# Weight transforms of a spectral transformer layer: column halves, another division between VectorE and GpSimd, and a later split of the inverse table

### What does this kernel compute?

```python
fft = lambda a: jnp.fft.fft(a, axis=-1)
x_hat = fft(x)
q = x @ Wq
k = fft(x @ Wk)
v = fft(x @ Wv)
attn = jnp.cumsum(jnp.conj(fft(q)) * k * v, axis=-2)
x_hat = x_hat + attn
source = x @ Ws
source_f = fft(source)
target = fft(x @ Wt)
t_args = jnp.conj(source_f) * x_hat
tr = jnp.concatenate([t_args.real, t_args.imag], axis=-1)
h = jax.nn.relu(tr @ W1 + b1) @ W2 + b2
x_hat = x_hat + target * h_complex - source_f * t_args   # h_complex: the halves of h
y = jnp.real(jnp.fft.ifft(x_hat, axis=-1))
# then layer norm, the FP4 feed-forward block, RMS norm, layer norm
```

### What was edited?

The first two weights are loaded, folded and split in two column halves, each with semaphore counts of its own; TensorE waits for the second half only ahead of the third row block. For these two weights VectorE makes sums, differences and all remainders. For the other three, VectorE makes the sum and both remainders, and GpSimd only the difference, which it begins when the sum is done. ScalarE and VectorE take the results of a weight out of PSUM before they split the weight two places on. The load of the inverse DFT table comes behind the weights' loads, and its split is in stage A of the first tile.

```diff
+            return [slice(c * HALF, (c + 1) * HALF) for c in range(2)] if w < 2 else [slice(0, D)]   # pieces(w)
@@ sync engine: loads
             sp.dma_start(raw(0)[:, 0:KH], dft).then_inc(ld_dft, 16)
-            sp.dma_start(raw(1), wT[0]).then_inc(ld_w[1], 16)
-            sp.dma_start(raw(2), wT[1]).then_inc(ld_w[2], 16)
-            sp.dma_start(praw[:, 0].rearrange("q h n -> q (h n)"), idft).then_inc(ld_idft, 16)
+            for w in range(2):
+                left_cols, right_cols = pieces(w)
+                sp.dma_start(raw(1 + w)[:, :, left_cols], wT[w][:, :, left_cols]).then_inc(ld_w[1 + w], 16)
+                sp.dma_start(raw(1 + w)[:, :, right_cols], wT[w][:, :, right_cols]).then_inc(ld_right[w], 16)
...
+            sp.dma_start(praw[:, 0].rearrange("q h n -> q (h n)"), idft).then_inc(ld_idft, 16)
@@ GpSimd
             def weight_dif(w):
                 r = raw(raw_of[w])
-                pool.wait_ge(ld_w[raw_of[w]], 16 * (1 + raw_of[:w].count(raw_of[w])))
-                if w >= 2:
-                    pool.wait_ge(w_lo[1], w - 1)
+                pool.wait_ge(w_sum, pieces_before(w + 1))
+                pool.wait_ge(w_lo[1], pieces_before(w - 1))
                 nc.gpsimd.tensor_tensor(wraw(w, 1), r[:, 0:2], r[:, 2:4], ALU.subtract).then_inc(w_dif, 1)
-            weight_dif(0)
-            for w in range(1, len(WEIGHTS)):
+            for w in range(2, len(WEIGHTS)):
                 weight_dif(w)
-                pool.wait_ge(w_hi, 2 * w + 2)
-                nc.gpsimd.tensor_tensor(wbuf(w)[:, 1, 2:4], wraw(w, 1), wbuf(w)[:, 0, 2:4].bitcast(F32), ALU.subtract
-                                        ).then_inc(w_lo[1], 1)
@@ ScalarE
             weight_hi(0)
+            weight_hi(1)
             for w in range(len(WEIGHTS)):
-                if w + 1 < len(WEIGHTS):
-                    weight_hi(w + 1)
-                    if w == 0:
-                        act.wait_ge(ld_idft, 16)
-                        nc.scalar.activation(arena[:, SLOT_IDFT], praw[:, 0], ACT.Copy).then_inc(i_hi, 1)
...
                 spectral_hi(w)
+                if w + 2 < len(WEIGHTS):
+                    weight_hi(w + 2)
...
+                            if (t, p) == (0, 0):
+                                act.wait_ge(ld_idft, 16)
+                                nc.scalar.activation(arena[:, SLOT_IDFT], praw[:, 0], ACT.Copy).then_inc(i_hi, 1)
@@ VectorE
-            weight_sum(0)
-            weight_lo(0, 0)
-            weight_lo(0, 1)
+            for w in range(2):
+                for i in range(2):
+                    weight_folded(w, i, 0)
+                    weight_folded(w, i, 1)
+                    weight_lo(w, i, 0)
+                    weight_lo(w, i, 1)
             for w in range(len(WEIGHTS)):
-                if w + 1 < len(WEIGHTS):
-                    weight_sum(w + 1)
-                    weight_lo(w + 1, 0)
-                if w == 0:
-                    dve.wait_ge(i_hi, 1)
-                    tt(arena[:, SLOT_IDFT + 1], praw[:, 0], arena[:, SLOT_IDFT].bitcast(F32), ALU.subtract).then_inc(i_lo, 1)
+                if w + 2 < len(WEIGHTS):
+                    weight_folded(w + 2, 0, 0)
...
                 spectral_lo(w)
+                if w + 2 < len(WEIGHTS):
+                    weight_lo(w + 2, 0, 0)
+                    weight_lo(w + 2, 0, 1)
...
+                if (t, p) == (0, 0):
+                    dve.wait_ge(i_hi, 1)
+                    tt(arena[:, SLOT_IDFT + 1], praw[:, 0], arena[:, SLOT_IDFT].bitcast(F32), ALU.subtract).then_inc(i_lo, 1)
@@ TensorE
-                        if k == 0:
-                            pe.wait_ge(w_lo[p], w + 1)
+                        if k == 0 or (k == KH and w < 2):
+                            pe.wait_ge(w_lo[p], pieces_before(w) + 1 + k // KH * (w < 2))
```

More of the change, by code:

```diff
@@ L292, in build @@
         ld_w = [sem(f"ld_w{i}") for i in range(3)]
+        ld_right = [sem(f"ld_right{i}") for i in range(2)]
         ld_stage, ld_u, ld_g, ld_res = sem("ld_stage"), sem("ld_u"), sem("ld_g"), sem("ld_res")
@@ L388, in build, with pieces, pieces_before @@
         raw_of = [1, 2, 0, 1, 0]
+        def pieces(w):
+            return [slice(c * HALF, (c + 1) * HALF) for c in range(2)] if w < 2 else [slice(0, D)]
+        def pieces_before(w):
+            return sum(len(pieces(v)) for v in range(w))
         def raw(i):
@@ L413, in _ @@
             sp.dma_start(raw(0), wT[2]).then_inc(ld_w[0], 16)
-            sp.wait_ge(w_sum, 1)
-            sp.wait_ge(w_dif, 1)
+            sp.wait_ge(w_sum, pieces_before(1))
+            sp.wait_ge(w_dif, pieces_before(1))
             sp.dma_start(raw(1), wT[3]).then_inc(ld_w[1], 16)
-            sp.wait_ge(w_sum, 2)
-            sp.wait_ge(w_dif, 2)
+            sp.wait_ge(w_sum, pieces_before(2))
+            sp.wait_ge(w_dif, pieces_before(2))
             sp.dma_start(stage[:, :], xT[0]).then_inc(ld_stage, 16)
-            sp.wait_ge(w_sum, 3)
-            sp.wait_ge(w_dif, 3)
+            sp.wait_ge(w_sum, pieces_before(3))
+            sp.wait_ge(w_dif, pieces_before(3))
             sp.dma_start(raw(0), wT[4]).then_inc(ld_w[0], 16)
+            sp.dma_start(praw[:, 0].rearrange("q h n -> q (h n)"), idft).then_inc(ld_idft, 16)
             def spill(t):
@@ L646, in weight_hi @@
             def weight_hi(w):
[L647 to L651, removed]
+                for i, cols in enumerate(pieces(w)):
+                    for p in range(2):
+                        act.wait_ge(w_dif if p else w_sum, pieces_before(w) + i + 1)
+                        if w >= 2:
+                            act.wait_ge(wf_mm, KT * (w - 1))
+                        nc.scalar.activation(wbuf(w)[:, 0, 2 * p:2 * p + 2, cols], wraw(w, p)[:, :, cols], ACT.Copy
+                                             ).then_inc(w_hi, 1)
             def spectral_hi(w):
@@ L659, in _ @@
             weight_hi(0)
+            weight_hi(1)
             for w in range(len(WEIGHTS)):
-                if w + 1 < len(WEIGHTS):
-                    weight_hi(w + 1)
-                    if w == 0:
-                        act.wait_ge(ld_idft, 16)
-                        nc.scalar.activation(arena[:, SLOT_IDFT], praw[:, 0], ACT.Copy).then_inc(i_hi, 1)
[L666 to L669, removed]
+                if w + 1 == len(WEIGHTS):
                     act.wait_ge(ld_stage, 16)
@@ L674, in _ @@
                 spectral_hi(w)
-            act.wait_ge(w_sum, len(WEIGHTS))
-            act.wait_ge(w_dif, len(WEIGHTS))
+                if w + 2 < len(WEIGHTS):
+                    weight_hi(w + 2)
+                if w == 2:
+                    act.wait_ge(ld_cst, 64)
+                    nc.scalar.activation(gus[:, :], gus16[:, :], ACT.Copy, scale=FP4_BIAS).then_inc(gu_scaled, 1)
+            act.wait_ge(w_sum, pieces_before(len(WEIGHTS)))
+            act.wait_ge(w_dif, pieces_before(len(WEIGHTS)))
             last_reader = {}
@@ L990, in _, with weight_folded, weight_lo @@
             nc.vector.memset(carry[:, :], 0.0).then_inc(set_dve, 1)
-            def weight_sum(w):
-                r = raw(raw_of[w])
-                dve.wait_ge(ld_w[raw_of[w]], 16 * (1 + raw_of[:w].count(raw_of[w])))
+            def weight_folded(w, i, p):
+                cols = pieces(w)[i]
+                r = raw(raw_of[w])[:, :, cols]
+                dve.wait_ge(*((ld_right[w], 16) if i else (ld_w[raw_of[w]], 16 * (1 + raw_of[:w].count(raw_of[w])))))
                 if w:
[L996 to L1002, removed]
+                    dve.wait_ge(w_lo[0], pieces_before(w))
+                tt(wraw(w, p)[:, :, cols], r[:, 0:2], r[:, 2:4], ALU.subtract if p else ALU.add
+                   ).then_inc(w_dif if p else w_sum, 1)
+            def weight_lo(w, i, p):
+                cols = pieces(w)[i]
+                dve.wait_ge(w_hi, 2 * (pieces_before(w) + i) + p + 1)
+                tt(wbuf(w)[:, 1, 2 * p:2 * p + 2, cols], wraw(w, p)[:, :, cols],
+                   wbuf(w)[:, 0, 2 * p:2 * p + 2, cols].bitcast(F32), ALU.subtract).then_inc(w_lo[p], 1)
             def spectral_lo(w):
@@ L1171, in pair @@
                 tt(W[3], W[3], xi, ALU.add).then_inc(dve_a, did("ux_i"))
-            dve.wait_ge(w_lo[1], len(WEIGHTS))
+            dve.wait_ge(w_lo[1], pieces_before(len(WEIGHTS)))
             for t in range(NT):
```

### What did one profiled run look like?

One profiled execution on the slowest core, in us unless ns is written; L12 is line 12 of the kernel. 1 busy time (PEld: TensorE's weight loads), 2 busy tenths in 40 slices (PEclk: granted clock), 3 DMA queues, 4 the chain that ended last, 5 costly groups with the idle time before them and its releaser, 6 DMA issues. The chain is left out here.

```text
span 983.5 us, 12828 instructions
## 1 busy us (share of the span) xinstructions
PE 943.9 (96%) x4320; PEld 777.8 (79%) x4320; DVE 693.0 (70%) x1107; ACT 408.4 (42%) x679; POOL 259.7 (26%) x205
## 2 busy tenths in 40 slices
PE   4899999999999999999999999999999999999994
PEld 4888888787888888788878888887877877877873
DVE  6868898888887554974796331246777688697695
ACT  3522323324235444333434243235336545545545
POOL 5500000000001202700470054007932343343442
PEclk9999999999999999999999999999999999999998
DMA  7102113132117523461344047420113003002002
GB/s 260 52 36 107 65 66 120 71 150 107 69 47 288 191 89 107 159 216 65 118 172 170 21 149 273 176 74 35 43 43 129 1 0 129 0 0 85 1 1 85
DMA packets 32493, 97.66 MB, mean 99 GB/s; under 512 B 3520, under 2 KB 3648, under 8 KB 31296
## 3 DMA queue, kind: packets, MB, share of 16 engines
q1 hardware_dynamic: 18336, 51.49, 14.3%
q10 hardware_dynamic: 9504, 28.84, 8.1%
q0 software_dynamic: 4608, 16.78, 4.6%
HBM read 64.59 MB, written 32.51 MB: 99 GB/s over the span
## 5 line engine op out<-in xcount | busy, mean ns | idle before, releaser
L1301 DVE SCALAR_TENSOR_TENSOR praw<-ps,gus,praw 128x512 f32<-128x512 f32 x264 | 183.2, 745 | 60.7 <-PE ps L1575 57.4
L1418 PE MATMUL ps<-rhs,arena 128*128 128x512 f32 x576 | 224.7, 390 | 0.9 <-DVE rhs L1153 0.9
L1419 PE MATMUL ps<-rhs,arena 128*128 128x512 f32 x576 | 224.3, 389 | 0.0
L1420 PE MATMUL ps<-rhs,arena 128*128 128x512 f32 x576 | 224.3, 389 | 0.0
L1270 DVE TENSOR_TENSOR hid<-act_h,hid 128x512 fp32r<-128x512 f32 x64 | 52.6, 821 | 145.7 <-ACT hid L774 145.4
L1574 PE MATMUL ps<-rhs,arena 128*128 128x512 f32 x352 | 139.1, 395 | 3.0 <-DVE rhs L1264 2.5
L1575 PE MATMUL ps<-rhs,arena 128*128 128x512 f32 x352 | 137.2, 390 | 0.0
L1418 PEld LDWEIGHTS ps<-rhs,arena 128*128 128x128 f32 x576 | 108.1, 188 | 24.2 <-DVE rhs L1153 1.7
L1420 PEld LDWEIGHTS ps<-rhs,arena 128*128 128x128 f32 x576 | 108.1, 188 | 22.8
L1419 PEld LDWEIGHTS ps<-rhs,arena 128*128 128x128 f32 x576 | 108.2, 188 | 22.0
L694 ACT ACTIVATE ev<-ps 128x512 f32<-128x512 f32 x96 | 57.1, 597 | 149.1 <-PE ps L1420 129.7
(11 more groups left out here) (172 smaller groups left out, 1452.6 us busy)
## 6 DMA issues: line engine op xcount, KB each, us to landing
praw<-w_d POOLq DMA_DIRECT2D x18, 512.0 KB, 5.0
wrk<-w_d POOLq DMA_DIRECT2D x14, 512.0 KB, 4.3
gu_d<-gu_out ACTq DMA_DIRECT2D x11, 512.0 KB, 2.9
dn_d<-dn_out ACTq DMA_DIRECT2D x11, 512.0 KB, 2.9
arena<-gu_d ACTq DMA_DIRECT2D x11, 512.0 KB, 3.2
arena<-dn_d ACTq DMA_DIRECT2D x11, 512.0 KB, 4.3
ev<-wT_d SPq DMA_DIRECT2D x4, 1024.0 KB, 6.7
stage<-xT_d SPq DMA_DIRECT2D x4, 1024.0 KB, 4.9
```

The lines of the kernel that those rows point to most:

```text
L1301: stt(acc(j, i), ps[:, bank[first][name, j, g]], gus[:, 2 * j + i, g:g + 1], acc(j, i), ALU.mult, ALU.add).then_inc(dve_c, VC.step(f"{name ...
L1418: nc.tensor.matmul(o, w_h, x_h, start=first, stop=False)
L1419: nc.tensor.matmul(o, w_h, x_l, start=False, stop=False)
L1420: return nc.tensor.matmul(o, w_l, x_h, start=False, stop=last)
```

### How fast was the old version?

| | |
|---|---|
| median of 3 runs | 984.76 us (984.71 to 986.24) |
| profiled execution, its own time | 985.27 us |
| span of its trace | 983.5 us |
| mean granted TensorE clock | 0.995 |
| TensorE matmuls busy | 943.9 us (96%) |
| VectorE busy | 693.0 us (70%) |
| ScalarE busy | 408.4 us (42%) |
| GpSimd busy | 259.7 us (26%) |
| TensorE's waits from 0 to 110 us: for a remainder by VectorE into arena | 14.3 us, the longest 12.7 |
| the same: for a remainder by GpSimd into arena or rhs | 1.3 and 1.2 us |

### What happened to the run time?

Faster: a run takes 1.0% less time than it did.

The changed kernel takes 975.35 us (median of 4 runs, 974.47 to 975.88), against 984.74 us before. The ratio is 0.990, with a 95% interval from 0.9887 to 0.9912: 9.4 us less. The profiled execution took 975.67 us, with a span of 973.8 us.

What follows compares the result with a forecast made beforehand. TensorE was taken to bound the kernel almost everywhere (96% busy), except in the weight transforms. Savings 3.2 + 5.7 - 0.6 = 8.3 us, perhaps one more, gave 9.3, or 975.5 us, between 973.8 and 979.

Steps and rivals of the forecast that it cites:

- That the gain reaches the end: Behind the weight transforms: what TensorE gains reaches the end, as later stages run in its order and VectorE and ScalarE wait for it.
- The first product: First weight: three half-width VectorE operations from 7.47 let TensorE begin near 9.5 instead of 12.73, saving 3.2 us.
- The waits between the weights: Later weights: VectorE 6.2 us a weight against TensorE's 5.8, perhaps 1 us of waits left, so 5.7 us saved.
- The 6.7 us of waits: From first product to tile: 10.7 us lost beyond full-rate matmuls, less 4 for the slow clock, leaves 6.7 of waits.
- The last PSUM subtraction: At the first tile: the last PSUM subtraction, now behind the tile's own, may cost 0.6 us.
- The slow clock: First matmuls in the transforms, 0.55 us long against 0.28 later: put at 4 us lost, which stays.
- The price of GpSimd beside the sum: Later weights before the change: VectorE's sum takes 3.08 us beside GpSimd's difference; after it, 1.2 was counted.
- The inverse table: Its split moves to where VectorE waits for ScalarE anyway, and costs nothing.
- the 1 us added for the early wait and the clock: First weight: perhaps one us more saved where the early wait inside it also shortens the slow clock.

### Why was the prediction right on the time, and wrong on some of its reasons?

**What decided the time.** The gain was made in the five weight transforms, where TensorE waits for the other engines, and its main cause is the round of the later weights: it took 8.04 us and takes 6.03. Before, it closed over three engines. GpSimd made a remainder and then a difference; VectorE's sum began 0.4 us after the difference, waited for it to end and lasted 3.08 us for 1.22; ScalarE's two copies took 2.0 us more, and only then could GpSimd make the next remainder. VectorE waited 1.12 us for the first copy in that time. Now VectorE makes both remainders, and the four PSUM subtractions (2.48 us) stand between the sum and the remainders. They fill the time of the copy, and GpSimd's difference runs beside them without holding them up, so VectorE has no idle time left and its own work is the round. The run that shows it exchanged only the order of these operations on VectorE, with the same operations on every engine: it took 982.34 us against 975.35, so 7.0 of the 9.4 us gained hang on that order. Of its cost of 2.5 us a weight, 1.1 is the wait for ScalarE's copy, and the rest is a remainder that waits for GpSimd's difference. The other large part is GpSimd's remainder: with it put back for the last three weights the kernel took 978.51 us, 3.2 more, as the next sum waited for it (3.44 us for 1.22). The parts can't be added, as each is measured with all others in place. What it is worth that VectorE alone makes the first two weights was not measured by itself.

**That the gain reaches the end.** The forecast was that TensorE bounds everything behind the transforms. The tile's first product came 10.53 us earlier, and 9.66 us were left near 890 us. No new wait came in the first stage, where the inverse table's split now is. What was lost is mainly one wait of 0.67 us in the second stage at 413 us, for VectorE. All six traces of kernels with column halves have it, and neither of the two without; its cause is open. The forecast didn't have this give-back.

**The first product, forecast near 9.5 and worth 3.2 us.** It came at 9.71 for 12.73, 3.0 us earlier, close to what was counted; in a second execution, whose first load landed later, it came at 10.68. But it isn't a term of its own. With the column halves undone the first product came 1.49 us later, the tile 0.94 us later, and the time was 975.44 us, not to be told from 975.35. The start was already at 11.20 with whole weights. Of the 1.5 us that this is better than before, 0.5 is the load, which VectorE took up at 7.48 for 8.01, and the rest is GpSimd, which no longer works beside VectorE there: before, the two remainders of the first weight took 5.53 us, the first of them 2.2, and whole on VectorE alone the two take 2.36. So only half of the 3.0 us is the halves', and what the halves gave was lost again, to VectorE's chain ahead of the tile and to the wait in the second stage. This is the step that failed: it took TensorE's start as the limit, where in the changed kernel VectorE, with no idle time listed from 7.49 to 43 us, is the limit, and TensorE waits 0.29 us for it at the tile.

**The waits between the weights.** The forecast was 6.2 us of VectorE for each weight (its terms add up to 6.1) against 5.8 of TensorE, with 1 us of waits left. The cadence is 6.03 us, and no wait is listed between the first product and the last. This term was right in its mechanism and 0.7 to 1 us too careful. The 6.7 us of waits that it started from were had by subtraction; the trace lists 4.7 behind the first product.

**The last PSUM subtraction, forecast to cost 0.6.** It was to fall behind the tile's own split, but it stands there in both kernels (VectorE's rows of the kernel before have the tile's at 47.38 and the last PSUM subtractions at 49.78), so there was no new order to pay for. What the tile waits is 0.29 us, and that is VectorE's pace.

**The slow clock.** The forecast held it at about 4 us that would stay. The transforms had 46 slow matmuls before and have 27 now; at 0.21 us for 0.12 each they cost 4.1 us before and 2.4 after. Fourteen of those before did not belong to the start: after waits of 0.6 and 1.2 us at 36 to 39 us the granted clock was at 0.50 (1.2 GHz) until 42 us. The waits that the change took away were followed by that price too, 1.3 us, and it didn't stay. The first matmuls are slow at a granted clock of 1.00 in the profile, so that their pace is the clock's is argued and not shown. Their number changes from one execution to another, 27 and 14 of the same changed kernel, with 31.98 and 31.96 us from the first product to the tile: there, with VectorE the limit, they cost nothing.

**The price of GpSimd beside the sum.** The forecast took the 3.08 us as what a sum costs beside GpSimd's difference. The run that put the difference beside the sum again, but 0.22 us behind it, took 974.58 us, no more than the changed kernel: the sum took 1.22 us and GpSimd waited, and the tile began 0.69 us sooner. It matters who begins first. The Trainium skill says this in SBUF — State Buffer, in the section Who interferes with whom: "Issue order, not op shape, decides who blocks." The traces agree, with 3.08 and 3.44 us for a sum that begins second and 1.22 for one that begins first.

**The inverse table, forecast to cost nothing in its new place.** This holds: the first tile shows no new wait. Its part of the gain, which the forecast gave no number, is small: with the split back among the transforms the kernel took 976.19 us, 0.8 us more, or 0.3 against the 975.86 of the changed kernel measured again (975.13 to 976.69), within whose spread it lies.

The time came out at 975.35 for 975.5 because errors cancelled. The forecast's sum was 8.3 us at the tile, and 10.5 were won there; the larger part of the 2.2 more is the slow matmuls that went away (1.7), the rest waits. Behind the tile 0.9 us were lost, and the 1 us added for the early wait and the clock made up the rest.

### What carries over to other kernels?

Where one engine makes several short steps with a trip to another engine between them, put its unrelated work (here the PSUM subtractions of the weight before) into that gap: the same operations in another order were worth 7 us of 982. Where VectorE reads both inputs from SBUF while GpSimd reads SBUF too, let the one on the critical chain begin first, or put a step with an input in PSUM there; count what the later one costs as a wait until the earlier one ends. An earlier first product was worth little here, as VectorE, not TensorE, ended last in that stage, while a load that landed 1 us later moved VectorE's chain and the tile by 1 us: look for the engine without gaps before pricing a start.

### What did the runs show of the hardware?

- VectorE's `tensor_tensor` with both inputs in SBUF and a GpSimd `tensor_tensor` exclude each other as a whole. GpSimd from 38.92 to 41.34, VectorE's sum begun at 39.34 ends at 42.42, 1.08 us after GpSimd's end. VectorE from 23.67 to 24.89, GpSimd's begun at 23.89 ends at 27.20, 2.31 us after VectorE's end. With one input in PSUM neither is longer: four subtractions take 2.48 us beside GpSimd's 2.46 us, and 2.48 us with GpSimd idle. The Trainium skill has in SBUF — State Buffer, section Who interferes with whom, that a VectorE instruction with one SBUF input doesn't contend with GpSimd outside the two-port modes, and one with two does where GpSimd reads SBUF; the trace agrees.
- TensorE, after two waits of 0.6 and 1.2 us in 3 us, ran at a granted clock of 0.50 from 40 to 42 us, and 14 matmuls took 0.21 us in place of 0.12. In the run with VectorE's order exchanged the same came once, after waits of 1.9 and 0.2 us (granted clock 0.58 and 0.56 from 34 to 38 us), and didn't come after waits of 1.6 and 0.2 us. With GpSimd's remainders back, three single waits of 1.1 us left it at 1.00.
- The first 12 to 32 matmuls of the eight traces took 0.21 us each too, while the profile's granted clock was 1.00.
- The first weight's load landed about 1 us later in some executions of the same kernel (VectorE took it up at 7.49 and at 8.46), and the whole chain moved with it.
